# SBUF places of the matmul operands in a non-local block in split f32

## The diff under test

The tiles are allocated in another order and two unused pads are put between them, so that each operand begins at a chosen place within 512 bytes. One f32 tile, `att_f`, shrinks from 8 to 7 rows; its eighth row was used only in the start, for a sum of weight blocks, which now lies in `probs`, with a wait until `probs` has been read. The instructions are otherwise the same. By the sizes of the tiles, each rounded up to 32 bytes, and a first tile at 128, the places are these (bytes modulo 512; every row of an operand within a tile is a multiple of 512 bytes, so all rows begin at the tile's place):

| product | stationary: before, after | moving: before, after |
|---|---|---|
| query projection, 512 columns | theta 128, 0 | split x 224, 0 |
| attention, 512 columns | vt 224, 0 | pt 320, 0 |
| scores, 256 columns | q 224, 128 | k 224, 320 |
| K, 256 columns | phi 128, 128 | xp 224, 320 |
| V, 256 columns | xp 224, 320 | g 128, 0 |
| output, 256 columns | z 128, 128 | att 320, 320 |

```diff
--- before.py
+++ after.py
@@ -89,34 +89,36 @@
             return ctx.enter_context(nc.semaphore(name))
 
 
-        theta = [sb(f"theta_{s}", [P, KT, D], f32r) for s in ("hi", "lo")]
-        phi = [sb(f"phi_{s}", [P, KT, D], f32r) for s in ("hi", "lo")]
-        gw = [sb(f"g_{s}", [P, KT, D], f32r) for s in ("hi", "lo")]
-        weights = [theta, phi, gw]
-        zw = [sb(f"z_{s}", [P, 7, TB * P], f32r) for s in ("hi", "lo")]
         bias = sb("bias", [P, NB], f32)
         phi_bias = sb("phi_bias", [P, DT], f32)
-
-        xb = [sb(f"x{i}", [P, KC, H], f32) for i in range(XB)]
-
-        xs = [[sb(f"x_split_{s}{i}", [P, KC, H], f32r) for s in ("hi", "lo")] for i in range(XS)]
-
-        x_top = [sb(f"x_top{i}", [P, TB, H], f32) for i in range(2)]
-        x_bot = sb("x_bot", [P, TB, H], f32)
-
-        pooled = sb("pooled", [P, KT, MH], f32)
-        xp = [sb(f"xp_{s}", [P, KT, M], f32r) for s in ("hi", "lo")]
-        q = [sb(f"q_{s}", [P, DT, H], f32r) for s in ("hi", "lo")]
-        k = [sb(f"k_{s}", [P, DT, M], f32r) for s in ("hi", "lo")]
-        vt = [sb(f"vt_{s}", [P, MT, D], f32r) for s in ("hi", "lo")]
-        probs = sb("probs", [P, NT, M], f32)
         negmax = sb("negmax", [P, NT], f32)
         rowsum = sb("rowsum", [P, NT], f32)
         rowinv = sb("rowinv", [P, NT], f32)
+
+        xp = [sb(f"xp_{s}", [P, KT, M], f32r) for s in ("hi", "lo")]
+        k = [sb(f"k_{s}", [P, DT, M], f32r) for s in ("hi", "lo")]
+        att = [sb(f"att_{s}", [P, 7, HB], f32r) for s in ("hi", "lo")]
+
+        sb("pad_stationary", [P, 80], f32)
+        phi = [sb(f"phi_{s}", [P, KT, D], f32r) for s in ("hi", "lo")]
+        zw = [sb(f"z_{s}", [P, 7, TB * P], f32r) for s in ("hi", "lo")]
+        q = [sb(f"q_{s}", [P, DT, H], f32r) for s in ("hi", "lo")]
+
+        sb("pad_rows", [P, 96], f32)
+        gw = [sb(f"g_{s}", [P, KT, D], f32r) for s in ("hi", "lo")]
+        theta = [sb(f"theta_{s}", [P, KT, D], f32r) for s in ("hi", "lo")]
+        xs = [[sb(f"x_split_{s}{i}", [P, KC, H], f32r) for s in ("hi", "lo")] for i in range(XS)]
+        vt = [sb(f"vt_{s}", [P, MT, D], f32r) for s in ("hi", "lo")]
+        pt = [sb(f"pt_{s}", [P, MT, H], f32r) for s in ("hi", "lo")]
+        weights = [theta, phi, gw]
+
+        xb = [sb(f"x{i}", [P, KC, H], f32) for i in range(XB)]
+        x_top = [sb(f"x_top{i}", [P, TB, H], f32) for i in range(2)]
+        x_bot = sb("x_bot", [P, TB, H], f32)
+        pooled = sb("pooled", [P, KT, MH], f32)
+        probs = sb("probs", [P, NT, M], f32)
         pt_raw = sb("pt_raw", [P, MT, H], f32)
-        pt = [sb(f"pt_{s}", [P, MT, H], f32r) for s in ("hi", "lo")]
-        att_f = sb("att_f", [P, 8, HB], f32)
-        att = [sb(f"att_{s}", [P, 7, HB], f32r) for s in ("hi", "lo")]
+        att_f = sb("att_f", [P, 7, HB], f32)
 
 
         bank = [ctx.enter_context(nc.psum_tensor(f"bank{i}", [P, 512], f32)) for i in range(8)]
@@ -189,7 +191,7 @@
 
         def z_sums(i):
 
-            return flat(att_f)[:, i * WP:(i + 1) * WP]
+            return flat(att_f)[:, i * WP:(i + 1) * WP] if i < 3 else flat(probs)[:, :WP]
 
         def steps(eng, step):
 
@@ -632,6 +634,7 @@
                 dve.wait_ge(z_sum, 1)
                 nc.vector.tensor_tensor(z_sums(2), z_sums(0), z_block(0), ALU.subtract).then_inc(z_sum, 1)
                 dve.wait_ge(z_sum, 3)
+                dve.wait_ge(pt_raw_done, P // Q)
                 nc.vector.tensor_tensor(z_sums(3), z_block(1), z_sums(2), ALU.subtract).then_inc(z_sum, 1)
 
             def lo_z():
```

More of the change, by code:

```diff
@@ L89, in sem @@
             return ctx.enter_context(nc.semaphore(name))
-        theta = [sb(f"theta_{s}", [P, KT, D], f32r) for s in ("hi", "lo")]
-        phi = [sb(f"phi_{s}", [P, KT, D], f32r) for s in ("hi", "lo")]
-        gw = [sb(f"g_{s}", [P, KT, D], f32r) for s in ("hi", "lo")]
-        weights = [theta, phi, gw]
-        zw = [sb(f"z_{s}", [P, 7, TB * P], f32r) for s in ("hi", "lo")]
         bias = sb("bias", [P, NB], f32)
         phi_bias = sb("phi_bias", [P, DT], f32)
+        negmax = sb("negmax", [P, NT], f32)
+        rowsum = sb("rowsum", [P, NT], f32)
+        rowinv = sb("rowinv", [P, NT], f32)
+        xp = [sb(f"xp_{s}", [P, KT, M], f32r) for s in ("hi", "lo")]
[12 more added lines that the diff above has]
+        weights = [theta, phi, gw]
         xb = [sb(f"x{i}", [P, KC, H], f32) for i in range(XB)]
-        xs = [[sb(f"x_split_{s}{i}", [P, KC, H], f32r) for s in ("hi", "lo")] for i in range(XS)]
         x_top = [sb(f"x_top{i}", [P, TB, H], f32) for i in range(2)]
@@ L107, in non_local_block @@
         pooled = sb("pooled", [P, KT, MH], f32)
-        xp = [sb(f"xp_{s}", [P, KT, M], f32r) for s in ("hi", "lo")]
-        q = [sb(f"q_{s}", [P, DT, H], f32r) for s in ("hi", "lo")]
-        k = [sb(f"k_{s}", [P, DT, M], f32r) for s in ("hi", "lo")]
-        vt = [sb(f"vt_{s}", [P, MT, D], f32r) for s in ("hi", "lo")]
         probs = sb("probs", [P, NT, M], f32)
-        negmax = sb("negmax", [P, NT], f32)
-        rowsum = sb("rowsum", [P, NT], f32)
-        rowinv = sb("rowinv", [P, NT], f32)
         pt_raw = sb("pt_raw", [P, MT, H], f32)
-        pt = [sb(f"pt_{s}", [P, MT, H], f32r) for s in ("hi", "lo")]
-        att_f = sb("att_f", [P, 8, HB], f32)
-        att = [sb(f"att_{s}", [P, 7, HB], f32r) for s in ("hi", "lo")]
+        att_f = sb("att_f", [P, 7, HB], f32)
         bank = [ctx.enter_context(nc.psum_tensor(f"bank{i}", [P, 512], f32)) for i in range(8)]
```

## What the kernel has to compute

```python
def _L0_conv_ref(x, theta_w, theta_b, phi_w, phi_b, g_w, g_b, z_w, z_b):   # x: 32 x 1024 x 32 x 32, f32
    B, C, H, W = x.shape                                                   # weights: 256 x 1024, z_w 1024 x 256
    q = einsum('bchw,dc->bdhw', x, theta_w) + theta_b[None, :, None, None]
    q = q.reshape(B, hp, H * W)
    xpool = _maxpool2(x)
    k = einsum('bchw,dc->bdhw', xpool, phi_w) + phi_b[None, :, None, None]
    v = einsum('bchw,dc->bdhw', xpool, g_w) + g_b[None, :, None, None]
    qk = einsum('bdn,bdm->bnm', q, k) * hp ** (-0.5)
    p = softmax(qk, axis=-1)
    vp = einsum('bdm,bnm->bdn', v, p).reshape(B, hp, H, W)
    out = einsum('bdhw,cd->bchw', vp, z_w) + z_b[None, :, None, None]
    return out + x
```

## Where the time went without the edit

| | |
|---|---|
| measured time | 2128.19 us median of 3 (2126.64 to 2128.87) |
| the profiled execution | 2126.72 us, span 2124.8 us |
| TensorE matmul | 2068.8 us busy, 97%, 13824 matmuls |
| TensorE weight load | 1889.3 us, 89% |
| VectorE, GpSimd, ScalarE | 74%, 65%, 61% |
| chain that ended last | TensorE 95%, VectorE 2%, GpSimd 1%, DMA 1% |
| transfers | 407.21 MB, mean 192 GB/s |

### Its profile

One profiled execution on the slowest core, in us unless ns is written; L12 is line 12 of the kernel. 1 busy time (PEld: TensorE's weight loads), 2 busy tenths in 40 slices (PEclk: granted clock), 3 DMA queues, 4 the chain that ended last, 5 costly groups with the idle time before them and its releaser, 6 DMA issues.

```text
span 2124.8 us, 41060 instructions
## 1 busy us (share of the span) xinstructions
PE 2068.8 (97%) x13824; PEld 1889.3 (89%) x13824; DVE 1567.0 (74%) x2617; ACT 1292.6 (61%) x2228; POOL 1377.9 (65%) x835
## 2 busy tenths in 40 slices
PE   5699999999999999999999999999999999999996
PEld 5599999999999999999999999999999999999995
DVE  6877768767778767778777678677677677687665
ACT  4656656656656656666656666556566566566553
POOL 4566667766667666677666667666667666677643
PEclk9899999999999999999999999999999999999998
DMA  6365565565665555674655664655655555655525
GB/s 218 109 207 170 201 222 188 187 202 171 209 227 173 202 188 175 209 233 168 202 178 186 217 218 167 209 171 202 217 199 182 206 171 199 227 181 194 201 100 176
DMA packets 212903, 407.21 MB, mean 192 GB/s; under 512 B 12688, under 2 KB 15760, under 8 KB 212880
## 3 DMA queue, kind: packets, MB, share of 16 engines
q1 hardware_dynamic: 212736, 406.90, 57.0%
q10 hardware_dynamic: 144, 0.01, 0.0%
HBM read 272.64 MB, written 134.22 MB: 191 GB/s over the span
## 4 chain that ended last, share of the span: by engine, by line
PE 95%; DVE 2%; POOL 1%; DMA 1%; ACT 0%; issue 0%; SPq 0%; DVEq 0%
PE bank L754 95%; DMA x<-x 1%; DVE pt_raw L603 1%; DVE z_lo L642 0%; POOL x_split_lo L501 0%; DVE phi_lo L567 0%; DVE x_top L621 0%; DVE x_bot L621 0%; DVE pooled L575 0%; ACT probs L415 0%; DVE att_f L633 0%; POOL pt_lo L511 0%; POOL att_f L514 0%; DVE q_lo L581 0%; POOL att_lo L519 0%
## 5 line engine op out<-in xcount | busy, mean ns | idle before, releaser
L501 POOL TENSOR_TENSOR x_split_lo<-x,x_split_hi 128x1024 fp32r<-128x1024 f32 x256 | 617.2, 2417 | 277.6 <-ACT x_split_hi L326 277.6
L754 PE MATMUL bank<-att_hi,z_hi 128*128 128x256 f32 x1792 | 497.4, 278 | 8.0 <-POOL att_lo L519 5.1
L754 PE MATMUL bank<-att_lo,z_hi 128*128 128x256 f32 x1792 | 496.8, 277 | 0.0
L754 PE MATMUL bank<-att_hi,z_lo 128*128 128x256 f32 x1792 | 496.7, 277 | 0.0
L603 DVE STREAM_TRANSPOSE pt_raw<-probs 32x256 f32<-32x256 f32 x1024 | 446.1, 436 | 17.5 <-ACT probs L415 0.9
L754 PE MATMUL bank<-x_split_hi,theta_hi 128*128 128x512 f32 x1024 | 407.4, 398 | 12.5 <-POOL x_split_lo L501 10.3
L754 PE MATMUL bank<-x_split_lo,theta_hi 128*128 128x512 f32 x1024 | 404.7, 395 | 0.0
L754 PE MATMUL bank<-x_split_hi,theta_lo 128*128 128x512 f32 x1024 | 403.7, 394 | 0.0
L621 DVE TENSOR_TENSOR x_top<-bank,x_top 128x512 f32<-128x512 f32 x512 | 334.8, 687 | 86.7 <-PE bank L754 79.8
L519 POOL TENSOR_TENSOR att_lo<-att_f,att_hi 128x512 fp32r<-128x512 f32 (+1 forms) x192 | 282.9, 1480 | 175.6 <-ACT att_hi L365 175.6
L326 ACT ACTIVATE x_split_hi<-x 128x1024 fp32r<-128x1024 f32 x256 | 270.7, 1058 | 158.7 <-PE bank L754 153.6
(11 more groups left out here) (64 smaller groups left out, 4077.7 us busy)
## 6 DMA issues: line engine op xcount, KB each, us to landing
x<-x SPq DMA_DIRECT2D x256, 512.0 KB, 3.9
x_top<-x SPq DMA_DIRECT2D x128, 512.0 KB, 7.0
x_bot<-x SPq DMA_DIRECT2D x128, 512.0 KB, 5.2
out<-x_top SPq DMA_DIRECT2D x128, 512.0 KB, 3.6
out<-x_bot SPq DMA_DIRECT2D x128, 512.0 KB, 6.7
x_top<-theta_wt SPq DMA_DIRECT2D x4, 256.0 KB, 6.8
x_bot<-phi_wt SPq DMA_DIRECT2D x4, 256.0 KB, 9.2
x_top<-g_wt SPq DMA_DIRECT2D x4, 256.0 KB, 5.9
```

Of the source, the lines that this page charges most:

```text
L501: nc.gpsimd.tensor_tensor(flat(lo), flat(x_chunk(s, c)), raw(flat(hi)), ALU.subtract).then_inc(x_ready, 1)
L754: last = nc.tensor.matmul(dst, stationary(a), moving(b), start=start and n == 0, stop=stop and n == len(PRODUCTS) - 1, skip_group_check=re ...
```

## Timing with the edit

The kernel needs nearly the same time, 0.31% less.

The changed kernel takes 2120.07 us (median of 7, 2119.22 to 2122.82) against 2126.68 us for the kernel before, timed beside it (median of 7): a ratio of 0.9969, 95% interval 0.9959 to 0.9978. That is 6.6 us faster, where 40 us had been forecast.

What follows compares the result with a forecast made beforehand. TensorE's matmul spacing, with the start and end, was taken to set the time. Gains of 18 us (K and scores), 5 (V) and 17 (512-column products) made 40: 2128 - 40 = 2088 us, range 2058 to 2120.

Steps and rivals of the forecast that it cites:

- What bounds the kernel: Steady part: TensorE busy for all 400 us of 400, so only matmul spacing and the start and end set the time.
- 512-column products, two thirds of 25 us: 3840 matmuls of 512 columns, moved to 0 and 0: 25 us at twice 113.8 ns, about two thirds counted, 17 us.
- The feared collision of two operands at 0: 512-column products at 0 and 0 slow to 240 ns or beyond, 23 to 46 us lost; slower kernel given 0.09.
- V, 5 us: V's 1536 matmuls of 256 columns, moved to multiples of 64 bytes, each gain 3.5 ns: 5 us.
- K and scores, 18 us: 3072 matmuls of K and scores, given the output pair's places, each gain about 6.0 ns: 18 us.
- The output pair stays: Output projection, operands kept at 128 and 320, was counted as unchanged at 113.8 ns, adding nothing to the sum.

## Review

### Why the prediction was wrong

The prediction said 2088 us and faster, since the matmuls' spacing alone sets the time and each pair of operand places within 512 bytes has a spacing of its own. The kernel took 2120.07 us, 6.6 us less than the 2126.68 before.

**What bounds the kernel: right.** TensorE is busy for all 400 us of a 400 us stretch in both kernels at full clock, and the sum of the stages' windows, 64.23 us a turn before and 64.03 after, accounts for nearly all of the gain (0.19 x 32 = 6.2 us of 6.6).

**512-column products, two thirds of 25 us: size near, reason wrong.** The prediction expected gains there because both operands would lie at multiples of 64 bytes. At 0 and 0 they went from 234 to 228 ns. That gave 0.51 us a turn for the query projection and 0.14 for attention, 21 us in all where 17 had been counted. But with TensorE alone 512-column products at 128 and 320, both multiples of 64, took 233 ns, like those at 128 and 224, and at 256 columns 0 and 0 and 320 and 320 took 120. So a multiple of 64 isn't what makes a pair fast; that 0 and 0 was fast at 512 columns was luck. The feared collision of two operands at 0 happened at 256 columns only: with every operand at 0 the 256-column products took 120 ns, the 512-column ones 229, and the kernel 2147.23 us.

**V, 5 us: the number right, in part by luck.** It went from 117.3 to 113.7 ns, 0.17 x 32 = 5.4 us. But its new pair, 320 and 0, also has two spacings. In the loop V comes right behind scores at 118 ns and is fast; in the start of the same kernel it comes right behind a K at 113 ns, and is at 118. With TensorE alone it was 113.6 ns behind a group at 128 and 320 that ran slow, and 117.8 behind a fast one. V's gain thus came along with the failure of scores.

**K and scores, 18 us: wrong.** They got the places of the fast pair, 128 and 320, and ran at 118 ns, not at 113.8. They gave 0.15 us a turn, 5 us, and so 13 us less than counted. What held them at the slow spacing is the same as in the next step.

**"The output pair stays": the step that failed.** The sum put the output projection at nothing, because both its operands keep their places. Its 5376 matmuls kept them and went from 113.7 to 118.3 ns; 0.78 us a turn, 25 us lost. Of the 40 us forecast, 25 and 13 fell away and 4 came on top at the 512-column products, which leaves 6. The prediction took a spacing for a property of the two places. It is not: with TensorE alone and the same addresses, a group of this pair takes 113.3 or 117.9 ns, by what ran ahead of it: 113.3 behind 512-column products at 128 and 224, 117.9 behind such products at 0 and 0. The kernel before interleaved its output projection with query products at 128 and 224; the change put these at 0 and 0.

**The main cause of the small gain** is therefore that the gain on the query products and the loss on the output projection come from one and the same move. Made alone in the kernel before, that move (theta and the split x, the two operands of the query products, to 0) brought the query products 0.53 us and cost the output projection 0.77 us a turn: 2135.88 us, slower than the kernel before (ratio 1.0035, interval 1.0023 to 1.0048). Undone alone in the changed kernel, it gave 2108.15 us, 12 us faster than the changed kernel: output 113.7 ns, K 113.3, query 233.3. Scores stayed at 118 ns there, right behind attention's products at 0 and 0. Moving the attention tiles back to the end of SBUF, at the same place modulo 512, changed nothing (2121.62 us), so position in the whole range is not it.

Nor was attention put back in the kernel with the slower query products: that scores would come to 113 ns there was not tried, nor whether V behind them would then go to 118 and take the gain back.

### What to carry to other kernels

Where TensorE never rests, measure the spacing of starts stage by stage before and after a change of places, also of the stages whose operands stay: the groups that run between them can move them from one spacing to another. Test a placement on the real order of groups, since a pair timed by itself shows only one of its spacings, and judge it at the column count that the kernel uses. Here the best kernel of the study was the one that left the 512-column query products at their slower places.

### What the runs showed of the hardware

- Each of these spacings is from one execution of a program or from the steady part of a kernel, at a granted clock of 1.00. The spacing of back-to-back matmuls of type fp32r depends on the places modulo 512 of both operands, with TensorE alone at work: at 256 columns 113.3 ns for 128 and 320, 117.9 for 320 and 0, 119.9 for 320 and 320, 120.0 for 0 and 0; at 512 columns 227.2 for 0 and 0, 233.3 for 128 and 224 and for 128 and 320. The address above 512 bytes made no difference (113.3 ns with the moving operand at 21824 and at 214336).
- One pair can have two stable spacings: about 113.3 and 117.8 ns for 128 and 320, and for 320 and 0. With 128 and 320 the one that it starts with depended on the group ahead: it was slow behind every group of 512 columns at 0 and 0, and fast behind every one at 128 and 224 or at 128 and 320. Behind 256-column groups at 224 and 128, which took 118.6 to 118.8 ns, it was fast once and slow once. Without a wait it lasts for at least 144 matmuls, through a second group of the same pair. 320 and 0 took the opposite of the spacing that the 128 and 320 ahead of it had: 117.8 behind 113.3, 113.6 behind 117.8; behind 512-column groups it was at 117.8 whether these lay at 0 and 0 or at 128 and 224.
- A wait can set it anew: after waits of about 0.5 us seven of eight groups of one pair settled at 113.3 ns and one at 117.8. In the last output projection of the kernel before, behind a wait of 3.7 us and a stretch at a granted clock of 0.50, it ran at 119 ns (2.85 us for 24); which of the two set it there is not shown.
